# Attention stage of a gated attention and feed-forward kernel: VectorE computes the gated products before the score step of each tile

## The chip, the cores and the metric

The kernel runs on the 8 cores of one Trainium2 chip. Each core gets one sequence of 4096 tokens by 1024 features in f32 and runs the same program; the cores do not talk to each other. The metric is the device time of the slowest core, in microseconds (us).

## The reference, cut to what matters

The layer is a gated attention unit with a layer norm behind it, then a two-layer feed-forward network with another. Attention works in groups of 256 tokens (two tiles of 128) and has a linear part over the whole sequence:

```python
hv = silu(normed @ W_h + b_h)                 # v, gate = halves of hv, 2048 wide each
qk = silu(normed @ W_qk + b_qk)               # 128 wide, scaled four ways: quad_q, lin_q, quad_k, lin_k
sim  = einsum('bgid,bgjd->bgij', quad_q, quad_k) / 256 + rel_pos_bias
attn = square(relu(sim))
quad_out = einsum('bgij,bgje->bgie', attn, v)
lin_out  = lin_q @ (sum over n of lin_k^T v / n)
out = gate * (quad_out + lin_out)
x   = layernorm(x + out @ W_o + b_o + x)
x   = layernorm(x + relu(x @ W1 + b1) @ W2 + b2)
```

## The kernel before

The program has one hand-written instruction stream for each engine and semaphores between them. No scheduler reorders anything: the order of the code in `emit_tensor`, `emit_vector`, `emit_scalar` and `emit_sync` is the order on TensorE (PE), VectorE (DVE), ScalarE (ACT) and the DMA queue of SyncE (SP). A loop `for tau in range(NT)` or `for t in range(NT)` runs over the NT = 32 tiles of 128 tokens.

There are three stages. The first projects every tile to v, gate and the four scaled qk heads, spills them to DRAM and sums up the linear part. The second, which the change is in, is the attention stage. The third is the feed-forward network.

In iteration tau of the attention stage the engines do this, in this order:

- PE (`emit_tensor`): the transposes `_emit_x2T` of a finished tile (tau - 4) (L830); `p2_quad(tau)`, which fills the four banks of the PSUM tensor E1, bank b by two matmuls with attnT (L724) and one with the linear part (L728); in even iterations `p2_sim(g + 1)` (L707), the scores of the next group g + 1, g = tau // 2, into the first 512 columns of E0; `p2_gatedT(tau - 1)`, sixteen transposes of the gated product gtm (L742) in four groups of four through two banks of E0, where groups 2 and 3 wait until ACT has copied groups 0 and 1 out; and `p2_Wo(tau - 1)`, the output projection in two halves h of one bias matmul (L758) and sixteen matmuls (L763) each.
- DVE (`emit_vector`): `p2_simb(g + 1)` in even iterations, which adds the position bias to the scores and writes `sims` (L1238), or `p2_attnT(g + 1)` in odd ones, which squares `sims` into attnT (L1245); `p2_gated(tau)`, four products of E1 and the gate into `gtm`, one for each bank (L1257); `p2_pre2ln(tau - 1)`, which adds twice x to the two halves of the output projection (L1268, L1274), then the row sum (L1278) and five small operations up to `rcp` (L1164 to L1173); and `p2_pre2ln_b(tau - 2)`, with `nms` (L1178) and the normalized tile `x2bf` (L1289).
- ACT (`emit_scalar`): the copies of `_emit_xfmev` (L1080); `p2_sqrt(tau - 2)` (L1008); in even iterations `p2_relu(g + 1)`, in place on `sims` (L981); `p2_gfmev(tau - 1)`, the four copies of the transposed product to `gfm` (L993); two loads of gate halves for the tiles after; `p2_x2f(tau - 3)` (L1015) and its store; `p2_ln2sq(tau - 1)`, the squares of `pre2` (L1001).

The waits that tie them are these. `p2_simb` waits for its scores (`c_sim`). `p2_gated(tau)` waits, bank by bank, for the quad matmuls (`c_qlin`), for its gate half, and for the transposes of the tile two before. `p2_relu` waits for `p2_simb` (`c_simb`), and since ACT runs in order, the four gfm copies are behind it. `p2_gatedT` groups 2 and 3 wait for those copies (`c_gtev`). The second half of `p2_Wo` waits for `c_simb` as well, since it reuses the bank of the scores. `p2_quad(tau)` waits for `p2_attnT` of its group (`c_attnT`) and for `p2_gated(tau - 1)`. ACT's loads of gate halves wait for `p2_gated(tau)` (`c_gated`), since they reuse its buffers:

```python
        def load_gate_half(k):
            u, h = divmod(k, 2)
            kp = k - 3
            if kp >= 0:
                tp, hp = divmod(kp, 2)
                wge(sc, "c_gated", 4 * tp + 2 * (hp + 1))
```

Of the kernel before, what the change touches and what calls it, by code (L numbers as in the profile page):

```python
# [61 lines left out]
def build_program(NT=32, dbg=False, phases=3):  # L62
# [221 lines left out]
    def wge(eng, nm, v):  # L284
        if v > 0:
            eng.wait_ge(S[nm], v)
# [801 lines left out]
    def emit_vector(ve):  # L1088
# [144 lines left out]
        def p2_simb(gg):  # L1233
            if not (0 <= gg < NG):
                return
            wge(ve, "c_sim", gg + 1)
            wge(ve, "c_relu", gg - 1)
            ve.tensor_tensor(T["sims"][:, (gg % 2) * 512:(gg % 2 + 1) * 512],  # L1238
                             E0[:, 0:512], T["biasT"][:], ALU.add).then_inc(S["c_simb"], 1)

        def p2_attnT(gg):
            if not (0 <= gg < NG):
                return
            wge(ve, "c_relu", gg + 1)
            ve.tensor_tensor(T["attnT"][:, (gg % 2) * 512:(gg % 2 + 1) * 512],  # L1245
                             T["sims"][:, (gg % 2) * 512:(gg % 2 + 1) * 512],
                             T["sims"][:, (gg % 2) * 512:(gg % 2 + 1) * 512],
                             ALU.mult).then_inc(S["c_attnT"], 1)

        def p2_gated(tau):  # L1250
            for b in range(4):
                wge(ve, "c_qlin", 4 * tau + b + 1)
                h = b // 2
                D["g2"].wait(ve, 2 * tau + h)
                wge(ve, "c_gtmm", 4 * tau - 4)
                gsl = ((2 * tau + h) % 3) * DM + (b % 2) * 512
                ve.tensor_tensor(T["gtm"][:, (tau % 2) * HID + b * 512:(tau % 2) * HID + (b + 1) * 512],  # L1257
                                 E1[:, b * 512:(b + 1) * 512],
                                 T["g2"][:, gsl:gsl + 512], ALU.mult).then_inc(S["c_gated"], 1)

        def p2_pre2ln(u):
            if not (0 <= u < NT):
                return
            D["x2"].wait(ve, u)
            wge(ve, "c_x2bf", u - 1)
            wge(ve, "c_x2f", u - 1)
            wge(ve, "c_womm", 2 * u + 1)
            ve.scalar_tensor_tensor(T["pre2"][:, (u % 2) * DM:(u % 2) * DM + 512],  # L1268
                                    T["x2t"][:, (u % 2) * DM:(u % 2) * DM + 512],
                                    2.0, E0[:, 1536:2048], ALU.mult, ALU.add).then_inc(S["c_p2h"], 1)  # L1270
            wge(ve, "c_womm", 2 * u + 2)
            wge(ve, "c_p2h", u + 1)
            vsync()
            ve.scalar_tensor_tensor(T["pre2"][:, (u % 2) * DM + 512:(u % 2) * DM + 1024],  # L1274
                                    T["x2t"][:, (u % 2) * DM + 512:(u % 2) * DM + 1024],
                                    2.0, E0[:, 0:512], ALU.mult, ALU.add).then_inc(S["c_pre2"], 1)
            wge(ve, "c_pre2", u + 1)
            vch(ve.reduce_sum(T["sums"][:, u:u + 1], T["pre2"][:, (u % 2) * DM:(u % 2 + 1) * DM], axis=AX))  # L1278
            wge(ve, "c_sqst", NT + u + 1)
            smalls_a(u, 1).then_inc(S["c_v2a"], 1)  # L1280

        def p2_pre2ln_b(u):
            if not (0 <= u < NT):
                return
            wge(ve, "c_s2a", u + 1)
            smalls_b(u, 1).then_inc(S["c_v2b"], 1)
            vsync()
            wge(ve, "c_x2T", 2 * u - 2)
            ve.tensor_scalar(T["x2bf"][:, (u % 2) * DM:(u % 2 + 1) * DM],  # L1289
                             T["pre2"][:, (u % 2) * DM:(u % 2 + 1) * DM],  # L1290
                             T["nmu"][:, u:u + 1], T["s_all"][:, u:u + 1],
                             ALU.add, ALU.mult).then_inc(S["c_x2bf"], 1)
# [2 lines left out]
        p2_attnT(0)  # L1295
        for tau in range(NT):
            g = tau // 2
            if tau % 2 == 0:
                p2_simb(g + 1)
            else:  # L1300
                p2_attnT(g + 1)
            p2_gated(tau)
            p2_pre2ln(tau - 1)
            p2_pre2ln_b(tau - 2)
        p2_pre2ln(NT - 1)
# [31 lines left out]
    with nc.Block() as block:  # L1337
        @block.vector
        def _(ve):
            emit_vector(ve)  # L1340

        @block.sync
        def _(sync):
            emit_sync(sync)

        @block.gpsimd
        def _(gp):
            emit_gpsimd(gp)

        @block.scalar  # L1350
        def _(sc):
            emit_scalar(sc)

        @block.tensor
        def _(tn):
            emit_tensor(tn)
# [35 lines left out]
```

## Time and profile before

| what | us |
|---|---|
| median of 2 runs (2394.14 to 2394.24) | 2394.19 |
| the profiled execution, device time | 2396.43 |
| its span, on the slowest core (core 2) | 2394.9 |
| spans of the 8 cores | 2387.9 to 2394.9 |
| mean granted TensorE clock of the cores | 0.959 to 0.963 |
| attention stage on core 2, from the first scores to the last transposes | 859 to 1380 |

The span runs from the first to the last instruction of a core; the profiled execution is 1.5 us longer than it and 2.24 us longer than the median. Times in the rows are us from the start of the span. "PEclk" or "granted clock" is the share of TensorE's full clock that the chip granted in a stretch: 1.00 is 2.4 GHz, 0.50 is 1.2 GHz. An idle time is put down to the engine and instruction whose signal came last.

### The profile page before, as it was taken

How to read it: one execution, taken by the hardware profiler on the slowest of the kernel's cores; microseconds unless marked ns; L12 is line 12 of the kernel's file. 1: busy time of each engine (PE TensorE's matmuls, PEld its weight loads, DVE VectorE, ACT ScalarE, POOL GpSimd, SP SyncE). 2: the span in 40 equal slices, each digit the busy share in tenths (PEclk: the TensorE clock that was granted, in tenths of full speed). 3: DMA queues.
4: the chain of work that ended last, by engine and by line, in shares of the span. 5: the costliest groups of instructions: out<-in, count | busy, mean ns of one | idle time of the engine just before them, and what ended most of it. 6: DMA issues, size and time to landing. Idle time of an engine off the chain costs nothing.

```text
span 2394.9 us, 27837 instructions; the slowest of 8 cores (2387.9 to 2394.9 us)
## 1 busy us (share of the span) xinstructions
PE 1988.6 (83%) x9313; PEld 859.0 (36%) x9498; DVE 518.1 (22%) x1046; ACT 768.8 (32%) x1256; POOL 96.7 (4%) x178
## 2 busy tenths in 40 slices
PE   0157899999999946888888769999999999998988
PEld 0013333333333313443343324344343434343433
DVE  0211222221221123554454401101010101020202
ACT  1344444444443312443344322222222222222231
POOL 1000110111111000000000000000000000000000
PEclk9968999999999978999999989999999999999999
DMA  9912444544544275666666362011111111120201
GB/s 153 148 38 81 124 138 135 143 127 125 143 113 107 85 238 185 200 201 201 199 201 200 118 201 62 27 44 44 44 45 44 44 44 44 36 71 1 71 1 53
DMA packets 125202, 256.26 MB, mean 107 GB/s; under 512 B 57629, under 2 KB 66150, under 8 KB 123016
## 3 DMA queue, kind: packets, MB, share of 16 engines
q1 hardware_dynamic: 80792, 129.40, 17.2%
q10 hardware_dynamic: 27648, 92.29, 11.4%
q0 software_dynamic: 16624, 32.79, 9.0%
q8 instruction: 80, 1.31, 0.2%
q14 instruction: 58, 0.48, 0.1%
HBM read 188.64 MB, written 112.20 MB: 126 GB/s over the span
## 4 chain that ended last, share of the span: by engine, by line
PE 75%; ACT 8%; issue 6%; DMA 6%; DVE 4%; SPq 1%; ACTq 1%; DVEq 0%; another core or an unknown queue 0%
PE E L640 19%; PE E L813 19%; PE E L796 18%; PE E L763 10%; PE E L637 3%; ACT h L1055 2%; ACT wh L908 2%; PE E L659 1%; DMA xt<-x 1%; PE E L742 1%; DMA w<-w1bf_sp 1%; ACT vt L890 1%; DVE sums L1278 1%; DVE pre L1274 1%; PE E L808 1%
## 5 line engine op out<-in xcount | busy, mean ns | idle before, releaser
L796 PE MATMUL E<-xfm,w 128*128 128x512 bf16 x2007 | 453.9, 381 | 74.7 <-ACT h L1055 58.6
L640 PE MATMUL E<-wh,nfm 128*128 128x512 bf16 x1992 | 494.9, 390 | 4.6 <-issue 2.7
L813 PE MATMUL E<-w,h 128*128 128x512 bf16 x2006 | 450.6, 379 | 2.3 <-issue 0.2
L796 PEld LDWEIGHTS E<-xfm,w 128*128 128x128 bf16 x2048 | 197.4, 98 | 330.0 <-issue 104.3
L813 PEld LDWEIGHTS E<-w,h 128*128 128x128 bf16 x2048 | 195.2, 98 | 241.2 <-issue 14.6
L1055 ACT ACTIVATE h<-E,b_fm 128x512 bf16<-128x512 f32 x256 | 173.5, 686 | 314.7 <-PE E L796 307.5
L640 PEld LDWEIGHTS E<-wh,nfm 128*128 128x128 bf16 x2048 | 182.9, 99 | 252.3 <-issue 78.6
L763 PE MATMUL E<-wo,gfm 128*128 128x512 bf16 x992 | 246.2, 401 | 3.3 <-issue 2.3
L1318 DVE TENSOR_TENSOR pre<-E,x2r 128x1024 f32<-128x1024 f32 x32 | 39.2, 1225 | 868.4 <-PE E L813 868.4
L637 PE MATMUL E<-bh_eff_bf,ones 1*128 1x512 bf16 x256 | 100.5, 393 | 90.5 <-ACT vt L890 45.3
L897 ACT ACTIVATE gt<-E 128x512 f32<-128x512 f32 x128 | 76.5, 597 | 246.2 <-PE E L640 238.7
L1062 ACT ACTIVATE sq<-pre 128x1024 bf16<-128x1024 f32 x32 | 33.8, 1057 | 375.0 <-DVE pre L1318 375.0
L763 PEld LDWEIGHTS E<-wo,gfm 128*128 128x128 bf16 x1024 | 99.4, 102 | 134.8 <-issue 39.7
L1227 DVE TENSOR_TENSOR linkv<-linkv,E 128x2048 f32<-128x2048 f32 x31 | 70.9, 2288 | 167.3 <-PE E L659 167.3
L724 PE MATMUL E<-v,attnT 128*128 128x512 bf16 x246 | 78.1, 397 | 31.9 <-DMA lq<-lq_sp 26.5
L890 ACT ACTIVATE vt<-E 128x512 bf16<-128x512 f32 x128 | 72.2, 595 | 91.0 <-PE E L640 87.1
L1001 ACT ACTIVATE sq<-pre 128x1024 bf16<-128x1024 f32 x32 | 33.8, 1057 | 209.5 <-DVE pre L1274 173.3
L742 PE MATMUL E<-ident,gtm 128*128 128x128 bf16 x512 | 44.9, 222 | 61.7 <-ACT gfm L993 49.9
L637 PEld LDWEIGHTS E<-bh_eff_bf,ones 1*128 1x128 bf16 x256 | 23.4, 91 | 175.5 <-issue 172.4
L1257 DVE TENSOR_TENSOR gtm<-E,g 128x512 bf16<-128x512 f32 x128 | 79.3, 679 | 8.2 <-DMA g<-g_sp 8.2
L602 PE MATMUL E<-ident,n 128*128 128x128 bf16 x128 | 13.1, 227 | 76.4 <-ACT n L860 76.1
L993 ACT CAST gfm<-E 128x512 bf16<-128x512 f32 x128 | 68.5, 585 | 9.8 <-PE E L742 5.9
(109 smaller groups left out, 1171.7 us busy)
## 6 DMA issues: line engine op xcount, KB each, us to landing
g_sp<-gt ACTq DMA_DIRECT2D x64, 512.0 KB, 2.7
g<-g_sp ACTq DMA_DIRECT2D x64, 512.0 KB, 6.0
xt<-x SPq DMA_DIRECT2D x32, 512.0 KB, 6.8
v_sp<-vt SPq DMA_DIRECT2D x32, 512.0 KB, 3.3
v<-v_sp SPq DMA_DIRECT2D x32, 512.0 KB, 5.6
x2t<-x SPq DMA_DIRECT2D x32, 512.0 KB, 4.0
x_sp<-x2f ACTq DMA_DIRECT2D x32, 512.0 KB, 5.5
x2r<-x_sp SPq DMA_DIRECT2D x32, 512.0 KB, 4.6
```

What stands on the lines that cost most here:

```text
L637: tn.matmul(pslc, T["ones1"][:], T["bh_eff_bf"][0:1, s * 512:(s + 1) * 512], start=True, stop=False)
L640: mm = tn.matmul(pslc, T["nfm"][:, sl2 + c * 128:sl2 + (c + 1) * 128], T["wh"][:, c * 2 * HID + s * 512:c * 2 * HID + (s + 1) * 512], star ...
L724: tn.matmul(ps, T["attnT"][:, a0:a0 + 128], T["v2"][:, (vtile % 3) * HID + b * 512:(vtile % 3) * HID + (b + 1) * 512], start=(j == 0), sto ...
L742: mm = tn.matmul(E0[:, bank + k * 128:bank + (k + 1) * 128], T["gtm"][:, (u % 2) * HID + ch * 128:(u % 2) * HID + (ch + 1) * 128], ID, sta ...
L763: mm = tn.matmul(ps, T["gfm"][:, (u % 2) * HID + k * 128:(u % 2) * HID + (k + 1) * 128], T["wo"][:, k * DM + h * 512:k * DM + (h + 1) * 51 ...
L796: mm = tn.matmul(ps, T["w1"][:, dc * 4096 + ci * 128:dc * 4096 + (ci + 1) * 128], T["xfm3"][:, (Ti % 2) * 4 * DM + dc * 512:(Ti % 2) * 4 * ...
L813: mm = tn.matmul(ps, T["h1"][:, ci * 512 + tt * 128:ci * 512 + (tt + 1) * 128], T["w2"][:, ci * DM + h * 512:ci * DM + (h + 1) * 512], sta ...
L890: sc.activation(T["vt"][:, (t % 2) * HID + s * 512:(t % 2) * HID + (s + 1) * 512], src_, AF.Silu).then_inc(S["c_hvev"], 1)
L897: sc.activation(T["gt"][:, gslot + (s % 2) * 512:gslot + (s % 2) * 512 + 512], src_, AF.Silu).then_inc(S["c_hvev"], 1)
L1055: sc.activation(T["h1"][:, ci * 512:(ci + 1) * 512], E0[:, (ci % 4) * 512:(ci % 4 + 1) * 512], AF.Relu, bias=T["b1_fm"][:, ci:ci + 1]).the ...
L1227: ve.tensor_tensor(T["linkv"][:], T["linkv"][:], E1[:, :], ALU.add).then_inc(S["c_lkvadd"], 1)
L1257: ve.tensor_tensor(T["gtm"][:, (tau % 2) * HID + b * 512:(tau % 2) * HID + (b + 1) * 512], E1[:, b * 512:(b + 1) * 512], T["g2"][:, gsl:gs ...
```

## The change

In the loop over the tiles on DVE, the call of `p2_gated(tau)` moves ahead of the two calls that alternate between even and odd tiles:

```diff
         p2_attnT(0)
         for tau in range(NT):
             g = tau // 2
+            p2_gated(tau)
             if tau % 2 == 0:
                 p2_simb(g + 1)
             else:
                 p2_attnT(g + 1)
-            p2_gated(tau)
             p2_pre2ln(tau - 1)
             p2_pre2ln_b(tau - 2)
```

No instruction is added, removed or altered, and the orders on PE, ACT, GpSimd and SP are the same as before.

DVE around an even tile of the steady part, before (sims is the score step for ACT's relu, gtm the four gated products, pre the two halves of the output sum):

```order
L1178 TENSOR_TENSOR nms<-nmu,s_all 128x1
L1289 TENSOR_SCALAR x2bf<-pre,nmu,s_all 128x1024
L1238 TENSOR_TENSOR sims<-E,biasT 128x512
L1257 TENSOR_TENSOR gtm<-E,g 128x512 x4
L1268 SCALAR_TENSOR_TENSOR pre<-x2t,E 128x512
L1274 SCALAR_TENSOR_TENSOR pre<-x2t,E 128x512
```

The same place now:

```order
L1178 TENSOR_TENSOR nms<-nmu,s_all 128x1
L1289 TENSOR_SCALAR x2bf<-pre,nmu,s_all 128x1024
L1257 TENSOR_TENSOR gtm<-E,g 128x512 x4
L1238 TENSOR_TENSOR sims<-E,biasT 128x512
L1268 SCALAR_TENSOR_TENSOR pre<-x2t,E 128x512
L1274 SCALAR_TENSOR_TENSOR pre<-x2t,E 128x512
```

The score step now stands behind the four products.

ACT around the same tile, in both kernels (the relu on sims, the gfm copies behind it, the gate loads and x2f):

```order
L1008 ACTIVATE s_all<-rcp 128x1
L981 ACTIVATE sims<-sims 128x512
L993 CAST gfm<-E 128x512 x4
L268 DMA g<-g_sp 128x1024 x2
L1015 ACTIVATE x2f<-pre,nms,s_all 128x1024
```

Nothing moved here; the relu is still ahead of the copies.

DVE around an odd tile, before:

```order
L1289 TENSOR_SCALAR x2bf<-pre,nmu,s_all 128x1024
L1245 TENSOR_TENSOR attnT<-sims 128x512
L1257 TENSOR_TENSOR gtm<-E,g 128x512 x4
L1268 SCALAR_TENSOR_TENSOR pre<-x2t,E 128x512
L1274 SCALAR_TENSOR_TENSOR pre<-x2t,E 128x512
```

The same place now:

```order
L1289 TENSOR_SCALAR x2bf<-pre,nmu,s_all 128x1024
L1257 TENSOR_TENSOR gtm<-E,g 128x512 x4
L1245 TENSOR_TENSOR attnT<-sims 128x512
L1268 SCALAR_TENSOR_TENSOR pre<-x2t,E 128x512
L1274 SCALAR_TENSOR_TENSOR pre<-x2t,E 128x512
```

The square that makes attnT now stands behind the four products.

## Rows read from the trace of the kernel before

**Rows 1.** The page, busy time of each engine: share of the span, instructions

```profile
PE 1988.6 (83%) x9313; PEld 859.0 (36%) x9498; DVE 518.1 (22%) x1046; ACT 768.8 (32%) x1256; POOL 96.7 (4%) x178
```

**Rows 2.** Waits, 930 to 1345 us: us in total, times, longest

```profile
DVE pre L1274 <- PE E L763: 90.6, 28, 3.3
...
PE E L742 <- ACT gfm L993: 46.2, 28, 3.0
...
ACT x2f L1015 <- DVE gtm L1257: 29.4, 15, 2.4
DVE pre L1268 <- ACT x2f L1015: 28.4, 14, 2.0
...
ACT sims L981 <- DVE sims L1238: 18.0, 13, 1.7
```

**Rows 3.** Timeline around an even tile: start, us, engine, line [idle before <- releaser]

```profile
1120.92 0.38 PE L728 MATMUL E<-linkv_bf,lq 128*128 128x512 bf16 x1
...
1122.06 0.81 DVE L1289 TENSOR_SCALAR x2bf<-pre,nmu,s_all 128x1024 bf16<-128x1024 f32 x1
1122.79 0.68 DVE L1238 TENSOR_TENSOR sims<-E,biasT 128x512 f32<-128x512 f32 x1
1123.39 2.47 DVE L1257 TENSOR_TENSOR gtm<-E,g 128x512 bf16<-128x512 f32 x4
1123.56 0.63 ACT L981 ACTIVATE sims<-sims 128x512 f32<-128x512 f32 x1 [1.35 <-DVE sims L1238]
1124.10 2.26 ACT L993 CAST gfm<-E 128x512 bf16<-128x512 f32 x4
...
1124.81 0.87 PE L742 MATMUL E<-ident,gtm 128*128 128x128 bf16 x8 [2.61 <-ACT gfm L993]
...
1131.35 0.69 DVE L1268 SCALAR_TENSOR_TENSOR pre<-x2t,E 128x512 f32<-128x512 f32 x1 [5.50 <-PE E L763]
```

**Rows 4.** Timeline around tile 2, the first whose score step PE's operands hold up

```profile
914.54 0.72 PE L724 MATMUL E<-v,attnT 128*128 128x512 bf16 x2
...
915.88 0.69 DVE L1238 TENSOR_TENSOR sims<-E,biasT 128x512 f32<-128x512 f32 x1 [25.79 <-PE E L707]
```

**Rows 5.** Timeline around an odd tile

```profile
1109.86 0.68 DVE L1245 TENSOR_TENSOR attnT<-sims 128x512 bf16<-128x512 f32 x1
1110.46 2.47 DVE L1257 TENSOR_TENSOR gtm<-E,g 128x512 bf16<-128x512 f32 x4
...
1113.56 1.24 ACT L1015 ACTIVATE x2f<-pre,nms,s_all 128x1024 f32<-128x1024 f32 x1 [2.37 <-DVE gtm L1257]
...
1114.97 0.69 DVE L1268 SCALAR_TENSOR_TENSOR pre<-x2t,E 128x512 f32<-128x512 f32 x1 [2.03 <-ACT x2f L1015]
...
1118.51 0.69 DVE L1274 SCALAR_TENSOR_TENSOR pre<-x2t,E 128x512 f32<-128x512 f32 x1 [2.85 <-PE E L763]
```

**Rows 6.** Stretches from one score step to the next: us, busy PE PEld DVE ACT POOL, PEclk, DMA

```profile
944.54:975.43 30.89, 27.04 (x140) 12.32 (x142) 14.69 (x31) 11.87 (x21) 0.00 (x0) 0.89 0.65 186
975.43:1004.15 28.72, 24.29 (x139) 11.62 (x142) 14.68 (x31) 11.85 (x21) 0.00 (x0) 1.00 0.69 220
1004.15:1034.17 30.02, 25.89 (x139) 11.93 (x142) 14.69 (x31) 11.85 (x21) 0.00 (x0) 0.94 0.65 198
...
1064.28:1092.70 28.42, 24.29 (x139) 11.63 (x142) 14.69 (x32) 11.85 (x21) 0.00 (x0) 1.00 0.68 209
...
1183.23:1214.26 31.03, 26.84 (x139) 12.38 (x142) 14.69 (x31) 11.85 (x21) 0.00 (x0) 0.89 0.68 187
...
1273.13:1303.23 30.10, 25.80 (x139) 12.05 (x142) 14.69 (x31) 11.85 (x21) 0.00 (x0) 0.94 0.63 188
```

**Rows 7.** Timeline, one tile near the stage's end, and the longer wait ahead of it

```profile
1346.26 3.63 PE L763 MATMUL E<-wo,gfm 128*128 128x512 bf16 x16
...
1357.45 0.61 PE L742 MATMUL E<-ident,gtm 128*128 128x128 bf16 x8 [3.24 <-ACT xfmt L1080]
...
1360.27 6.12 PE L763 MATMUL E<-wo,gfm 128*128 128x512 bf16 x16
```

## The prediction

> **What bounds the kernel now.** I read four views. The page's busy times come first: PE works 83% of the span and DVE 22% [rows 1], so a change of order on DVE can only matter through whom DVE keeps waiting. Then I read the waits in the steady part of the attention stage, where 28 tiles pass, 13 of them even and with a score step: PE's largest idle time is the one that ends with ACT's gfm copies, 46.2 us in 28 waits, the longest 3.0 us, and ACT itself waits 13 times for DVE's score step, 18.0 us [rows 2]. These are the two links of one chain. The timeline of an even tile shows it whole [rows 3]. PE has done the quad matmuls, the scores and the first eight transposes of the tile before, and then stands still for 2.61 us. In that time DVE ends x2bf, starts the score step at once (1122.79), ACT waits 1.35 us for it, does the relu (1123.56), starts the gfm copies (1124.10), and PE resumes at 1124.81. Nothing else ends PE's wait: the relu is ahead of the copies on ACT, and the score step is ahead of the relu. So in an even tile DVE's score step is on the path that sets the end. The last view is that of the stretches from one score step to the next [rows 6]: a pair of tiles takes 28.4 to 28.7 us where PE kept its full clock and 30.0 to 31.0 us where it did not.
>
> **The even tiles, directly.** The change puts four gated products between x2bf and the score step. DVE comes late to this place: PE's last matmul for this tile's E1 bank started at 1120.92 with 0.38 us, 1.5 us before DVE is free, so the first product can start where the score step started, at about 1122.79, and nothing of the four is hidden behind waiting [rows 3]. Four products take 2.47 us from the first start to the last end; one follows another after 0.60 us, as the first product does the score step (1123.39 less 1122.79). The score step therefore starts 4 x 0.60 = 2.40 us later, and so do relu, copies, the other eight transposes and the whole output projection. Queued behind the late score step on DVE are the two halves of pre; L1268 there waited 5.50 us for PE before, so DVE has room, but PE, whom it waits for, is itself 2.40 us late. Queued behind the relu on ACT are the copies (on the path), the gate loads and x2f; these move along by the same 2.40 us and have the room of that 5.50 us. The wait of PE grows from 2.61 to about 5.0 us. The score step stands 13 times in this stretch, each time with no idle time of DVE ahead of it (the view of waits has no row for it): 13 x 2.40 = 31.2 us.
>
> **Tiles 0, 2 and 30.** Tile 30 has no further group, so it has no score step and costs nothing. At tile 2 DVE had been idle for 25.79 us when the score step started at 915.88, since PE's operands were late [rows 4]. There the products can follow the quad matmuls bank by bank, and only the last is left when the scores are ready: the last pair of attnT matmuls starts at 914.54, the last product can start at about 915.6, and the score step 0.60 us behind it, 0.3 us later than before. Tile 0 is in front of the same long wait for operands, which swallows its 0.6 us. Together 0.3 us.
>
> **The odd tiles.** The products come 0.60 us earlier and attnT 2.40 us later. attnT was done at 1110.54, and PE wants it only behind the projection, whose end lets L1274 start at 1118.51 [rows 5]: at about 1112.9 it is still 5 us early, so it costs nothing; its cover would be gone only if DVE came more than 5 us later. The earlier products shorten ACT's wait of 2.37 us ahead of x2f, and with it DVE's wait of 2.03 us for L1268. But L1274 behind that waits another 2.85 us for PE's projection, so the 0.6 us are swallowed there. Value 0, bounds 0 and -0.6 us in each of 14 tiles.
>
> **PE's clock.** The trace has no wait of 5 us in the steady part, so I bound what it does to the clock. Today's waits of about 2.6 us are followed, in 9 of the 12 pairs from 944.54 to 1303.23, by a stretch at half speed: the granted clock is 0.94 over 7 pairs (30.02 the first, 30.10 the last, 30.17 their mean), 0.89 over 2 (30.89 and 31.03 us), and 1.00 over 3 (28.42 twice, 28.72 us) [rows 6]. Against 28.52 us, the mean of those at full clock, a light fall costs 1.65 us and a double one 2.44 us: 7 x 1.65 + 2 x 2.44 = 16.4 us today. Near the end of the stage there is one longer wait, 3.24 us, and behind it the first half of the projection took 6.12 us in place of 3.63 us, 2.5 us more [rows 7]. The eight transposes ahead of it, 0.87 us at full clock [rows 3], would take up to as long again at half; with half of that, an estimate, one such fall costs 2.9 us. After the change every even tile has a wait longer than any of these. If all 13 falls were light, the clock would cost 21.5 us, 5.1 more than today; if all were like the double ones, 31.7 us, 15.3 more; if all were like the one behind 3.24 us, 37.7 us, 21.3 more. I take the middle of the last two, 2.67 us a tile, since the row nearest in length to 5 us is the last and the nearest in place is the second: 34.7 less 16.4 is 18.3 us. The lower end is 0, the falls of today unchanged; less than nothing I exclude, since a longer pause leaves PE less busy. The far upper end is both halves of the projection at half speed, 2 x 2.5 + 0.4 = 5.4 us a tile, 53.8 us more.
>
> The Trainium skill, page "TensorE: Matmul & The Clock Gate", section "HAM oscillation — how this bites in real kernels", says that where a wait of PE crosses the gate's limit in every tile, PE pays the slow restart in every tile. The limit that it gives lies above today's waits and below the coming ones, so by the page none of today's tiles would pay and all 13 of the changed kernel would; with 2.67 us each and nothing to take off, the time would be 16.4 us above my sum. Rows 6 speak against its first half: 9 of 12 pairs pay already.
>
> **The sum.** 31.2 + 0.3 + 0 + 18.3 = 49.8 us on the profiled execution of 2396.43 us, which gives 2446.2 us. That execution is 2.24 us above the median of the runs shown, so for the median I take 2444.0 us. About 2% either way, 47.9 us (up to 2442.1 us), is what a measurement of this kernel can tell from no change.
>
> **Rivals.**
> - The delay alone: PE loses the 31.5 us, and the clock falls as lightly as today, or lightly in all tiles (0 to 5.1 us). That gives 2425.7 to 2430.8 us. For it: 7 of the 9 falls are light, and at some places no fall follows 2.6 us. Against it: one fall behind 3.24 us was already heavy.
> - The order makes no difference: DVE gets to the products while PE is still at the quad matmuls, as in tile 2, and each even tile costs 0.3 us. 15 x 0.3 = 4.5 us, 2398.7 us. For it: DVE works only half of this stretch (14.69 us of 28.42 [rows 6]). Against it: in 13 of 16 places the score step had no idle time ahead, because pre, the sum and the small operations of the tile before end only then.
> - Faster: the products are what keeps the odd tiles' x2f and pre back (ACT waits 29.4 us in 15 places, DVE 28.4 us in 14 [rows 2]), and 0.6 us earlier in 14 tiles gives 8.4 us back, while PE's wait in the even tiles is ended by the copies' own speed and not by the relu. That gives 2385.8 us. It decides from the point where L1274 no longer waits for PE; now it waits 90.6 us in 28 places [rows 2], which is against it, and so is ACT's wait for the score step.
> - The clock stays at half through most of the projection: 3.5 us or more a tile, 13 x 3.5 less 16.4 is 29.1 us, together 2454.8 us or more. For it: a wait of 5 us is beyond all rows; against it: in no row does the half speed last past the first half of the projection.
> - Each long wait adds a fall of its own, and the falls of today stay where they are, because something other than the 2.6 us waits makes them: 13 x 2.67 = 34.7 us on top of the 31.5, with nothing to take off, 2460.4 us. For it: 3 pairs have the same wait and no fall. Against it: all 9 falls lie behind such a wait. The Trainium skill's page named above would bring this out.
>
> **How the numbers follow.** The forecast (a double or heavy fall in nearly all even tiles, 2436 to 2450 us) 0.62; the delay alone 0.21; the long half speed 0.08; no difference 0.05; faster 0.02; falls on top 0.02. My range is 2428 to 2453 us: below it are the last cases and a part of the delay alone, above it most of the long half speed, together 2 in 10. Of the forecast's own 0.62 I put 0.36 above 2442.1 us; with the two higher cases slower by over 2% has 0.46, within 2% 0.53 and faster by over 2% 0.01 (the faster rival is itself within 2%).
>
> **What would show it.** In the trace of the changed kernel the score step of an even tile starts about 2.4 us behind x2bf's end, ACT's wait for it grows from 1.35 to about 3.75 us (13 waits, some 49 us in all), and PE's wait for gfm in an even tile from 2.61 to 5.0 us (28 waits, some 77 us). PE's wait for attnT stays absent. A pair of tiles takes 33.2 to 33.9 us, with a granted clock of 0.88 to 0.91 over it and no pair at 1.00; the stage from 859 us ends about 50 us later, and the feed-forward stage takes as long as before. Wrong would be: a pair of 31 to 32.6 us with the clock at 0.94 (the delay alone), a score step that starts with DVE idle ahead (no difference), or PE's wait unchanged at 2.6 us, which would mean that the relu was not what it waited for.

## The result and the profile after

| what | before | after |
|---|---|---|
| median, us (8 and 9 runs) | 2395.55 | 2440.46 |
| ratio after / before, 95% interval | | 1.0187 [1.0176, 1.0198] |
| profiled execution, us | 2396.43 | 2446.25 |
| span of the slowest core, us | 2394.9 (core 2) | 2444.7 (core 7) |
| spans of the 8 cores, us | 2387.9 to 2394.9 | 2413.7 to 2444.7 |

The changed kernel is 1.87% slower, 44.8 us [42.2, 47.4]. (Some runs of this case, one of these nine at 2742.6 us among them, had one die at a lower clock; all ratios and the means over cores given below leave such runs out, the median of nine does not.) The forecast was 49.8 us more, 2444.0 us.

Busy time by engine, from the page of the kernel after; beside [rows 1] DVE's and ACT's grew by 1 us each, since the work is the same, and PE's by 32.1 us. Not all of that is half speed: 185 of PE's 9498 records are missing from the trace of the kernel before (9313 in [rows 1]). A kernel below that behaves like it, with only the odd half of the change, has all 9498 and shows 2002.0 us, 18.7 us less than here:

```profile
PE 2020.7 (83%) x9498; PEld 863.7 (35%) x9498; DVE 519.0 (21%) x1046; ACT 769.8 (31%) x1256; POOL 96.5 (4%) x178
```

Waits of the kernel after from 930 to 1400 us, which answer to [rows 2] (us in total, times, longest):

```profile
DVE pre L1268 <- PE E L763: 141.6, 29, 9.1
...
PE E L742 <- ACT gfm L993: 78.0, 29, 5.4
...
ACT sims L981 <- DVE sims L1238: 49.1, 13, 4.1
...
ACT x2f L1015 <- DVE gtm L1257: 21.0, 15, 1.8
```

ACT's 13 waits for the score step grew from 18.0 to 49.1 us, by 31.1 us, and PE's wait for the gfm copies from 46.2 to 78.0 us, by nearly the same (the stretch is longer than that of [rows 2], and one of the 29 waits is an odd tile's that [rows 2] does not hold). The third figure that moved is ACT's wait ahead of x2f, from 29.4 to 21.0 us: the products are earlier in odd tiles, as they were meant to be, and the whole of DVE's wait for x2f ahead of L1268 (28.4 us in [rows 2]) has gone with it. It only turned into a wait for PE.

Timeline of the kernel after around an even tile, to be laid beside [rows 3]:

```profile
1115.68 0.38 PE L707 MATMUL E<-qq,qkk 128*128 128x256 bf16 x2
...
1116.60 0.81 DVE L1289 TENSOR_SCALAR x2bf<-pre,nmu,s_all 128x1024 bf16<-128x1024 f32 x1
1117.33 2.48 DVE L1257 TENSOR_TENSOR gtm<-E,g 128x512 bf16<-128x512 f32 x4
1119.73 0.68 DVE L1238 TENSOR_TENSOR sims<-E,biasT 128x512 f32<-128x512 f32 x1
1120.50 0.63 ACT L981 ACTIVATE sims<-sims 128x512 f32<-128x512 f32 x1 [3.74 <-DVE sims L1238]
...
1121.75 1.07 PE L742 MATMUL E<-ident,gtm 128*128 128x128 bf16 x8 [5.00 <-ACT gfm L993]
...
1123.29 6.05 PE L763 MATMUL E<-wo,gfm 128*128 128x512 bf16 x16
...
1129.44 0.69 DVE L1268 SCALAR_TENSOR_TENSOR pre<-x2t,E 128x512 f32<-128x512 f32 x1 [9.03 <-PE E L763]
```

The four products start where the score step started before, 0.73 us behind the start of x2bf; the score step starts 2.40 us behind them (1119.73 less 1117.33), though its scores have been ready since about 1116.1. ACT's wait is 3.74 in place of 1.35 us, PE's 5.00 in place of 2.61 us. Behind the wait the first half of the projection takes 6.05 us; at full clock it takes 3.63 us [rows 7].

Stretches of the kernel after from one score step to the next on core 7, which answer to [rows 6] (us, busy time of PE, PEld, DVE, ACT, POOL, then granted clock, DMA share, GB/s):

```profile
1020.59:1054.31 33.72, 27.56 (x142) 12.39 (x142) 14.69 (x32) 11.86 (x21) 0.00 (x0) 0.88 0.59 177
1054.31:1086.55 32.24, 26.08 (x142) 12.04 (x142) 14.69 (x32) 11.86 (x21) 0.00 (x0) 0.91 0.57 185
...
1119.73:1153.38 33.65, 27.49 (x142) 12.39 (x142) 14.69 (x32) 11.86 (x21) 0.00 (x0) 0.90 0.58 176
1153.38:1185.83 32.45, 26.04 (x142) 11.98 (x142) 14.70 (x31) 11.94 (x21) 0.00 (x0) 0.95 0.57 187
```

No pair is left at full clock. The 12 pairs of core 7 take 32.2 to 33.9 us, 3 of them (32.24, 32.45 and 32.16 us) less than the 33.2 us that I had put as the least. I use one figure from here on: the mean pair, which is the time from the score step of tile 4 to that of tile 28, divided by the 12 pairs between, averaged over the 8 cores of a profiled execution. It is 29.79 us before and 33.17 us after. The difference of 3.38 us times 13 even tiles is 43.9 us, so the measured 44.8 us is all found in the even tiles, with some 1 us around tile 2. The feed-forward stage starts at 1444.0 us on core 7 and lasts 1000.7 us to the end of the span; before it started at 1394.2 on core 2 and lasted 1000.7 us as well.

The profiled execution is 5.8 us above the median. On its slowest core the clock fell also around tile 2: from the score step of tile 2 to that of tile 4 core 7 took 35.8 us, the other seven 31.0 to 32.6 us.

### The profile page after: what moved, and what is told of

Read it like the earlier page. It is cut to its first block, busy times and chain, and to the rows that moved or that the text cites. A ratio compares the mean times of both kernels' runs of the same rounds, so it can differ in the third digit from the quotient of the medians.

```text
span 2444.7 us, 28022 instructions; the slowest of 8 cores (2413.7 to 2444.7 us)
## 1 busy us (share of the span) xinstructions
PE 2020.7 (83%) x9498; PEld 863.7 (35%) x9498; DVE 519.0 (21%) x1046; ACT 769.8 (31%) x1256; POOL 96.5 (4%) x178
## 3 DMA queue, kind: packets, MB, share of 16 engines
q10 hardware_dynamic: 27648, 92.29, 10.8%
## 4 chain that ended last, share of the span: by engine, by line
PE 77%; ACT 7%; DMA 5%; issue 5%; DVE 4%; SPq 1%; ACTq 1%; DVEq 0%
PE E L640 19%; PE E L813 18%; PE E L796 18%; PE E L763 10%; PE E L637 3%; ACT h L1055 2%; DMA xt<-x 2%; ACT wh L908 2%; PE E L742 1%; PE E L659 1%; DVE gtm L1257 1%; PE E L758 1%; ACT vt L890 1%; DMA w<-w1bf_sp 1%; PE E L724 1%
## 5 line engine op out<-in xcount | busy, mean ns | idle before, releaser
L640 PE MATMUL E<-wh,nfm 128*128 128x512 bf16 x2048 | 504.3, 391 | 0.0
L763 PE MATMUL E<-wo,gfm 128*128 128x512 bf16 x1024 | 262.1, 414 | 0.0
L742 PEld LDWEIGHTS E<-ident,gtm 128*128 128x128 bf16 x512 | 33.3, 103 | 112.3 <-issue 110.1
```

The lines of the kernel that those rows point to most:

```text
L640: mm = tn.matmul(pslc, T["nfm"][:, sl2 + c * 128:sl2 + (c + 1) * 128], T["wh"][:, c * 2 * HID + s * 512:c * 2 * HID + (s + 1) * 512], star ...
L742: mm = tn.matmul(E0[:, bank + k * 128:bank + (k + 1) * 128], T["gtm"][:, (u % 2) * HID + ch * 128:(u % 2) * HID + (ch + 1) * 128], ID, sta ...
L763: mm = tn.matmul(ps, T["gfm"][:, (u % 2) * HID + k * 128:(u % 2) * HID + (k + 1) * 128], T["wo"][:, k * DM + h * 512:k * DM + (h + 1) * 51 ...
```

## The experiments

**Each half of the change alone.** The first kernel puts the products ahead in even tiles only, the second in odd tiles only:

```diff
             if tau % 2 == 0:
+                p2_gated(tau)
                 p2_simb(g + 1)
             else:
                 p2_attnT(g + 1)
-            p2_gated(tau)
+                p2_gated(tau)
```

Expected of the even half:

> The four products stand ahead of the score step in even tiles only; odd tiles are as before. Theory (the late score step of the even tiles is the whole cause): the whole slowdown stays, 2438 to 2445 us, ratio to the kernel before 1.018 to 1.020, a pair of tiles 33.2 us. Rival (the odd tiles, where attnT comes 2.4 us later and the products 0.6 us earlier, carry a part): clearly less than 1.018, or more if the odd half of the change gave something back (up to 8.4 us, 2448 us).

Expected of the odd half:

> The four products stand ahead of the attnT step in odd tiles only. Theory: no difference, 2394 to 2397 us, ratio 0.999 to 1.001; ACT's wait ahead of x2f falls from 29.4 us to some 21 us in 15 places without any gain. Rival (x2f and pre of the odd tiles are on the path): up to 8.4 us faster, ratio 0.9965. Rival (attnT 2.4 us later is wanted by PE): slower, with a wait of PE for attnT in the trace.

Measured: the even half 1.0206 [1.0182, 1.0230], the odd half 1.0004 [0.9993, 1.0015]. The even half is the whole slowdown, the odd half nothing. (The three runs behind the 1.0206 are 2448.0, 2441.6 and 2439.2 us; the first, the profiled one, has a clock of its own kind, told in the last section.) In the odd half ACT's wait ahead of x2f did fall to 19.6 us in 14 places, and DVE's wait ahead of L1268 for x2f turned into one for PE, without any gain: waits of 930 to 1345 us, second kernel,

```profile
DVE pre L1268 <- PE E L763: 96.4, 28, 6.4
DVE pre L1274 <- PE E L763: 93.1, 28, 3.3
...
PE E L742 <- ACT gfm L993: 45.5, 28, 3.0
```

where [rows 2] has L1268 waiting for x2f in 14 places. PE's wait for the copies is what it was. The mean pair is 29.76 us. In the profile of the even half, the first six pairs on core 0 are those of the changed kernel to 0.2 us (33.0, 33.9, 33.7, 32.2, 33.2, 33.6 us); the later ones are not a clean measure, as told in the last section.

**The dose.** One and two of the four products ahead of the score step in even tiles, the others behind it (k is 1 or 2):

```diff
-        def p2_gated(tau):
-            for b in range(4):
+        def p2_gated(tau, lo=0, hi=4):
+            for b in range(lo, hi):
...
             if tau % 2 == 0:
+                p2_gated(tau, 0, k)
                 p2_simb(g + 1)
+                p2_gated(tau, k, 4)
             else:
                 p2_attnT(g + 1)
-            p2_gated(tau)
+                p2_gated(tau)
```

> In even tiles one product stands ahead of the score step and three behind it. Direct delay 13 x 0.60 = 7.8 us in both theories. Theory (a longer pause also lengthens or multiplies the stretches at half clock): 12 to 14 us more than before, 2408 to 2410 us, ratio 1.0050 to 1.0060, with all 13 even tiles followed by half clock, most of them light. Rival (the clock falls as often as before): 7.8 us, ratio 1.0033.

> In even tiles two products stand ahead of the score step and two behind it. Direct delay 13 x 1.20 = 15.6 us. Theory (clock term grows with the pause): 24 to 27 us more than before, about 2421 us, ratio 1.010 to 1.0115. Rival (clock as before, the delay alone): 15.6 us, ratio 1.0065. Rival (clock term comes only with pauses over about 4 us): between the two, near 1.0070 to 1.0085, light falls in all tiles.

Measured: 1.0067 [1.0047, 1.0087] with one, 1.0127 [1.0107, 1.0147] with two. The delay alone (1.0033 and 1.0065) is outside both intervals. With two, the ratio is also above what I expected of my theory (1.010 to 1.0115, of which only the upper part lies in the interval); the mean pair of 31.68 us, 13 x 1.89 = 24.6 us, agrees with it. That is 5.8 us short of the 30.4 us of the ratio, which goes by the slowest core. By the mean span of the 8 cores the difference is 26.7 us (2412.8 less 2386.1), 2.1 us from the pairs'; the other 3.7 us are there because the measured time stands 10.8 us above that mean in place of 7.1 us, that is, because the cores lie farther apart. Timeline of an even tile with two ahead:

```profile
1133.85 1.28 DVE L1257 TENSOR_TENSOR gtm<-E,g 128x512 bf16<-128x512 f32 x2
1135.05 0.68 DVE L1238 TENSOR_TENSOR sims<-E,biasT 128x512 f32<-128x512 f32 x1
1135.65 1.28 DVE L1257 TENSOR_TENSOR gtm<-E,g 128x512 bf16<-128x512 f32 x2
...
1137.07 1.07 PE L742 MATMUL E<-ident,gtm 128*128 128x128 bf16 x8 [3.81 <-ACT gfm L993]
1138.61 6.16 PE L763 MATMUL E<-wo,gfm 128*128 128x512 bf16 x16
```

The score step is 1.20 us late, PE's wait is 2.61 + 1.20 = 3.81 us. With one ahead it is 3.21 us, and the first half of the projection took 5.27 us:

```profile
1130.19 0.87 PE L742 MATMUL E<-ident,gtm 128*128 128x128 bf16 x8 [3.21 <-ACT gfm L993]
1131.31 5.27 PE L763 MATMUL E<-wo,gfm 128*128 128x512 bf16 x16
```

Each product ahead costs 0.60 us of delay, to the hundredth, and something on top.

**The clock term by itself.** The next two kernels keep every delay and only keep PE busy in its pause. In the even tiles 4 to 28 PE does n extra matmuls into a free PSUM bank between the second and third group of transposes; their result is not used and is overwritten by the projection. n is 16 in the changed kernel, 6 in the kernel before:

```diff
             for b in range(4):
                 if b >= 2:
+                    if b == 2 and u % 2 == 1 and 3 <= u <= 27:
+                        wge(tn, "c_pre2", u)
+                        for _ in range(n):
+                            tn.matmul(E0[:, 1536:2048], ID, T["wo"][:, 0:512],
+                                      start=True, stop=True)
                     wge(tn, "c_gtev", 4 * u + b - 1)
```

> The changed kernel with 16 extra matmuls of 128x512 (ident and W_o into a free PSUM bank, result not used) in PE's pause of the even tiles 4 to 28; at full clock they take 3.4 us of the 5.0 us pause, so the delay of the score step is untouched and only PE's activity differs. Theory (delay 31 us plus half clock): the half clock behind the even tiles goes, a pair takes 30.9 to 31.0 us, and the time falls by 13 x 2.25 = 29 us from 2440.5 to about 2411 us, ratio to before 1.0065. Rival (the half clock costs nothing because PE is not the bound behind the pause, or it is not made by the pause): the time stays at 2438 to 2445 us.

> The kernel before with 6 extra matmuls in PE's pause of 2.6 us in the even tiles 4 to 28 (1.3 us of it). Theory: the 9 to 10 falls of the clock go, pairs take 28.4 to 28.7 us, 16 us less than before, 2379 us, ratio 0.993. Rival: unchanged, 1.000, or slower if the extra matmuls delay the transposes behind them.

Measured for the changed kernel with 16 extra matmuls: 1.0064 [1.0038, 1.0090] to the kernel before, 1.0065 expected. Its timeline in an even tile (line numbers are 5 higher from there on; L741 are the extra matmuls, L747 the transposes, L768 the projection):

```profile
1132.10 3.62 PE L741 MATMUL E<-wo,ident 128*128 128x512 bf16 x16
...
1135.24 0.68 DVE L1243 TENSOR_TENSOR sims<-E,biasT 128x512 f32<-128x512 f32 x1
1136.02 0.63 ACT L986 ACTIVATE sims<-sims 128x512 f32<-128x512 f32 x1 [3.74 <-DVE sims L1243]
1137.26 0.87 PE L747 MATMUL E<-ident,gtm 128*128 128x128 bf16 x8 [1.54 <-ACT gfm L998]
...
1138.38 3.63 PE L768 MATMUL E<-wo,gfm 128*128 128x512 bf16 x16
```

ACT waits 3.74 us for the score step as in the changed kernel, the third group of transposes starts no later in the chain (1.24 us behind the relu's start, there 1.25 us), and yet the projection takes 3.63 us. The mean pair is 31.13 us, 30.8 us where no fall is left. So 2.04 us of the changed kernel's 33.17 us, 26.5 us over 13 tiles, are half clock that goes when the pause is filled, and 1.0064 is what the delay costs when the falls of the kernel before are paid back too. One or two falls a core are left.

For the kernel before with 6 extra matmuls the result is 0.9970 [0.9944, 0.9996] where I expected 0.993. The falls went on some cores and stayed on others (on 13 tiles: 1, 3, 3, 3, 5, 5, 9 and 9), since 1.3 us of idle time were left, and the time is that of the slowest core. That asked for a longer filling, 10 extra matmuls:

> The kernel before with 10 extra matmuls in the pause of the even tiles (2.15 of the 2.61 us) in place of 6. Theory: the pause that is left is too short anywhere for a fall of the clock, all pairs of tiles but the first take 28.4 to 28.8 us on all cores, 16 us less than before, ratio 0.993. Rival (the extra matmuls delay the transposes behind them): pairs of more than 28.8 us without a fall.

Measured: 0.9934 [0.9916, 0.9953]. An even tile in its timeline:

```profile
1113.18 2.32 PE L741 MATMUL E<-wo,ident 128*128 128x512 bf16 x10
...
1115.95 0.87 PE L747 MATMUL E<-ident,gtm 128*128 128x128 bf16 x8 [0.46 <-ACT gfm L998]
...
1117.07 3.63 PE L768 MATMUL E<-wo,gfm 128*128 128x512 bf16 x16
```

and from 1000 to 1200 us its granted clock is 1.00, against 0.94 in the same stretch of the kernel before (first the filled kernel, then the kernel before; columns as in [rows 6]):

```profile
1000.00:1200.00 200.00, 187.80 (x1070) 87.90 (x1069) 103.74 (x212) 82.94 (x147) 0.00 (x0) 1.00 0.68 211
```

```profile
1000.00:1200.00 200.00, 172.04 (x925) 79.53 (x940) 97.95 (x202) 79.44 (x141) 0.00 (x0) 0.94 0.63 195
```

The mean pair is 28.54 us, which is the 28.52 us of the prediction's pairs at full clock. Cores with no fall left show 28.49 us, so the 28.52 us that I take for full clock is 0.03 us too high. The first half of the projection takes 3.63 us in all 13 filled tiles on all 8 cores. Of my expectation one thing missed: single falls stayed, at most one on a core and most of them in the second pair. They lie in odd tiles, where nothing was filled; on core 0 the pause ahead was 0.99 us, and the projection behind it took 5.31 us. So a fall can come behind a pause of 1 us too, and what brings on these few is open.

**The link.** If ACT's relu, standing ahead of the gfm copies, is what ties PE to DVE's score step, then moving it behind them must free PE in both kernels:

```diff
-            if tau % 2 == 0:
-                p2_relu(g + 1)
             p2_gfmev(tau - 1)
+            if tau % 2 == 0:
+                p2_relu(g + 1)
```

> The kernel before with ACT's relu moved from ahead of the four gfm copies to behind them. Theory (the relu in front of the copies is the link that lets DVE's score step hold PE up): PE's wait in even tiles falls from 2.61 to about 0.7 us as in odd tiles, 13 x 1.9 = 24.7 us, and with such short waits the clock does not fall, 16.4 us more, together 41 us, about 2354 us, ratio 0.983. Rival (PE's wait is ended by the copies' own start or by the square root step): less than 5 us.

> The changed kernel with ACT's relu behind the gfm copies. Theory: with the link gone the order on DVE no longer matters, the same time as the kernel before with the relu moved, about 2354 us, ratio to before 0.983. Rival (the products ahead hold up PE through something else too, for example the second half of the projection, which waits for the score step as well): 2 us or more slower for each even tile, 2380 us or more.

> The kernel with the relu behind the gfm copies once more, in more rounds, to narrow its interval: 38 to 42 us faster than before, ratio 0.982 to 0.984.

Measured: the kernel before with the late relu 0.9812 [0.9750, 0.9874], and again, 0.9809 [0.9783, 0.9835]; the changed kernel with the late relu 0.9812 [0.9752, 0.9871]. The order of products and score step on DVE, worth 1.87% with the relu in front, is worth nothing with the relu behind. The two intervals alone would leave room for half a per cent, but the mean pair is 26.57 us in both (26.61 us in the first run of the former), where the order was worth 3.38 us a pair before. Timeline of an even tile of the former, second run:

```profile
1128.40 0.81 DVE L1289 TENSOR_SCALAR x2bf<-pre,nmu,s_all 128x1024 bf16<-128x1024 f32 x1
1129.13 0.68 DVE L1238 TENSOR_TENSOR sims<-E,biasT 128x512 f32<-128x512 f32 x1
1129.17 0.87 PE L742 MATMUL E<-ident,gtm 128*128 128x128 bf16 x8 [0.83 <-ACT gfm L993]
...
1130.30 3.63 PE L763 MATMUL E<-wo,gfm 128*128 128x512 bf16 x16
1130.62 0.63 ACT L981 ACTIVATE sims<-sims 128x512 f32<-128x512 f32 x1
```

PE resumes while DVE is just starting the score step, after 0.83 us, and the clock is full. This tile is one of the longer ones, its wait was 2.82 us in the kernel before; in most even tiles the wait is 0.68 us against 2.61 us. This version beats both kernels, by 1.9% and 3.7%. It is a little better than the 38 to 42 us that I gave it (45.8 us of 2398.3, interval 39.6 to 52.0).

**The other direction.** For even tiles the score step goes ahead of nms and x2bf, in place of behind them:

```diff
         for tau in range(NT):
             g = tau // 2
-            if tau % 2 == 0:
-                p2_simb(g + 1)
-            else:
+            if tau == 0:
+                p2_simb(1)
+            elif tau % 2 == 1:
                 p2_attnT(g + 1)
             p2_gated(tau)
             p2_pre2ln(tau - 1)
+            if tau % 2 == 1:
+                p2_simb(g + 2)
             p2_pre2ln_b(tau - 2)
```

> The opposite move: for even tiles DVE does the score step ahead of nms and x2bf of the tile before, so that it starts some 0.9 us earlier (1121.9 in place of 1122.8 in the timeline of the kernel before). Theory (PE's pause follows the score step one for one, and the half clock follows the pause): PE's wait in even tiles falls from 2.61 to about 1.7 us, 13 x 0.9 = 11.7 us, and with hardly any fall of the clock some 13 to 16 us more, together 2368 to 2373 us on a chip where the kernel before takes 2396 us, ratio 0.988 to 0.991. Rival (x2bf later holds up PE's transposes or ACT): less than 5 us, or slower.

Measured: 0.9941 [0.9886, 0.9995]; the mean pair is 28.13 us, 27.5 us where no fall is left. In its timeline

```profile
1112.80 0.69 DVE L1238 TENSOR_TENSOR sims<-E,biasT 128x512 f32<-128x512 f32 x1
1113.48 0.81 DVE L1289 TENSOR_SCALAR x2bf<-pre,nmu,s_all 128x1024 bf16<-128x1024 f32 x1
...
1114.84 0.87 PE L742 MATMUL E<-ident,gtm 128*128 128x128 bf16 x8 [1.71 <-ACT gfm L993]
```

PE's wait is 1.71 us, 0.90 us shorter, as expected. The ratio shows a smaller gain than I forecast (0.988 to 0.991, which the interval reaches with its lower end), but it goes by the slowest core, and one of its four runs took 2394.5 us. By the mean pairs the gain is 13 x 1.66 = 21.6 us, by the mean of the 8 cores 22.0 us (2367.4 against 2389.4), just short of the 23 to 28 us that I had expected. The delay gave its 11.7 us; the clock gave 9.9 us and not 13 to 16, since 2 to 6 falls were left on each core, where I had hardly any.

**All of them side by side.** Delay is that of the score step against the kernel before; pause is PE's in an even tile; the last column is the mean pair less 28.52 us and less the delay, that is, what half clock costs in each even tile (as a mean over tiles with a fall and without, and with what falls there are in odd tiles).

| kernel | delay | PE's pause | mean pair | half clock |
|---|---|---|---|---|
| score step earlier | -0.90 | 1.71 | 28.13 | 0.51 |
| before, 10 extra matmuls | 0 | 0.46 left | 28.54 | 0.02 |
| before, 6 extra matmuls | 0 | 1.3 left | 29.12 | 0.60 |
| before | 0 | 2.61 | 29.79 | 1.27 |
| one ahead | 0.60 | 3.21 | 30.77 | 1.65 |
| two ahead | 1.20 | 3.81 | 31.68 | 1.96 |
| after | 2.40 | 5.00 | 33.17 | 2.25 |
| after, 16 extra matmuls | 2.40 | 1.54 left | 31.13 | 0.21 |

## Why the prediction was right

**What bounds the stage.** The chain of score step, relu, copies and transposes is shown: moving only the relu out of it takes PE's wait in even tiles from 2.61 to 0.68 us (from 2.82 to 0.83 us in the tile shown) and makes the order on DVE irrelevant.

**The even tiles, directly: right.** 2.40 us a tile is read off the timeline on all three engines, and the filled kernel pays it without a fall of the clock: 30.81 us in most of its pairs, against 28.42 us in those of the kernel before that keep full clock. 13 x 2.40 = 31.2 us against 31.1 us by which ACT's wait grew and 31.8 us by which PE's did. Nothing was hidden by waiting of DVE, because in all 13 places the products ran where the score step had run.

**Tiles 0, 2 and 30: right in kind.** At tile 2 the products followed the quad matmuls bank by bank and the last ended just ahead of the score step; on core 7:

```profile
917.15 0.69 DVE L1257 TENSOR_TENSOR gtm<-E,g 128x512 bf16<-128x512 f32 x1 [0.41 <-PE E L728]
917.76 0.68 DVE L1238 TENSOR_TENSOR sims<-E,biasT 128x512 f32<-128x512 f32 x1
```

The scores' matmuls started at 916.75 with 0.38 us, so the score step came 1.01 us behind them. Before it came 0.56 us behind them (their start at 915.32, the step at 915.88), so the delay is 0.45 us where I had 0.3.

**The odd tiles: right.** The odd half alone measures 1.0004 [0.9993, 1.0015]. The 0.6 us that the faster rival lived on came true as earlier products and was swallowed by PE's projection, as the row of L1274 had said.

**PE's clock: right in kind, too large in size.** This is the term of the sum that was mis-sized: 18.3 us in the prediction, 44.8 - 31.5 = 13.3 us by the measured times and 13 x (2.25 - 1.27) = 12.7 us by the mean pairs. That all 13 tiles would fall was right. That each costs 2.67 us, the mean of a double fall and of the one behind 3.24 us, was not: it is 2.25 us. That is also where one of my signs of being wrong came up in part: pairs of 31 to 32.6 us. On every core 3 of the 12 pairs take 32.1 to 32.5 us, 2.40 us of delay and a light fall as in the rival; the other 9 take 33.0 to 34.1 us, and so the mean lies with the forecast. On core 7 the tile at 1119.73 took 33.65 us with the first half of its projection at 6.05 us, which is the heavy case; the one at 1153.38, behind a pause of the same 5.0 us, took 32.45 us with 4.60 us for it:

```profile
1155.40 1.07 PE L742 MATMUL E<-ident,gtm 128*128 128x128 bf16 x8 [5.01 <-ACT gfm L993]
1156.40 0.60 PE L758 MATMUL E<-bo_bf,ones 1*128 1x512 bf16 x1
1156.94 4.60 PE L763 MATMUL E<-wo,gfm 128*128 128x512 bf16 x16
```

Equal pauses get unequal falls, as before the change; I had taken all of the coming ones for heavy. Why the second is lighter I did not test; its clock is back at full sooner (4.60 us is less than half of the sixteen matmuls at half speed). The section of the Trainium skill that I cited ("TensorE: Matmul & The Clock Gate", "HAM oscillation — how this bites in real kernels") is right that a pause in every tile is paid in every tile, here 13 of 13. Its limit for such a pause is not what this kernel shows: 9 to 10 of 13 tiles fall behind 2.61 us, all behind 3.21 us. The rival in which 13 falls come on top of today's is out: filling the pause removes them all but one or two a core.

**The delay alone** (2425.7 to 2430.8 us) is excluded by the result's interval and by the dose: with one and two products ahead the intervals lie above the pure delay. **No difference** and **faster** are out with the even and the odd half. **The long half speed** (3.5 us a tile) did not occur: in the timeline of the changed kernel the second half of the projection is at full clock.

## What to carry to other kernels

Before an instruction is moved on an engine that is idle most of the time, look at who waits for the ones behind it: here an engine at 22% held up the one at 83% through a third that runs in order. If a side result has to pass in front of urgent work on an in-order engine, take it out of the way there (the relu behind the copies, 1.9%), before tuning the order of its producer. And price a pause of PE with the half speed behind it: here the pause of 2.6 us cost another 1.3 us on the average, and 2.4 us more of pause another 1.0 us.

## What the runs showed of the hardware that I had not expected

- Filling PE's pause with useless matmuls makes the kernel faster, 0.9934 [0.9916, 0.9953] with ten 128x512 matmuls in each of 13 tiles. It gives back all of the half clock behind those pauses.
- The cost of half clock grows smoothly with the pause, 0.5, 1.3, 1.65, 1.96 and 2.25 us for pauses of 1.7, 2.6, 3.2, 3.8 and 5.0 us; I had thought of it in steps. What the mean hides is that below 3 us the number of falls changes (2 to 6 of 13 tiles on a core for 1.7 us, 9 to 10 for 2.6 us), and from 3.2 us on, where all 13 fall, their length.
- In the profile of the kernel with the even half alone, the granted clock between the falls to half was 0.81 in place of 1.00 on every core, for some 155 to 160 us each, with its start between 1152 and 1254 us. From 1247 to 1277 us on its slowest core, between two falls:

```profile
1247.00:1277.00 30.00, 26.16 (x128) 11.67 (x125) 14.70 (x30) 8.01 (x15) 0.00 (x0) 0.81 0.60 183
```

In such a pair PE's pause is 4.48 us in place of 5.00, so the pause is not what is longer there, and the second half of the projection takes 4.38 us in place of 3.63. The attention stage of the changed kernel's profile shows nothing like it; what brought it about is open. Pairs of tiles took up to 36.6 us there.
